# One transfer of 4864 bytes a partition per expert, with w2 in two chunks of 128 rows

**Profile.** The page is one execution under the profiler, slowest core; times in us unless marked ns, Lnnn a source line. Parts: engine busy times, 40 slices in busy tenths (PEclk is TensorE's granted clock), DMA queues, the critical chain, the costliest instruction groups (busy, mean ns, idle before and its releaser), DMA issues. The chain is left out here.

```text
span 962.1 us, 21445 instructions
## 1 busy us (share of the span) xinstructions
PE 795.3 (83%) x6384; PEld 494.9 (51%) x6384; DVE 564.4 (59%) x1200; ACT 415.2 (43%) x992; POOL 416.2 (43%) x407
## 2 busy tenths in 40 slices
PE   4889999999398878887993699999488788888893
PEld 4556566666254444443452477777354454444452
DVE  3355455555559356665736476776659256666635
ACT  2354344445031246665740355454132147665640
POOL 1032132323412437775730466465522527776630
PEclk9999999999779989999997899999789989999997
DMA  8200000000114929999304000000114929999305
GB/s 319 112 2 1 0 0 0 0 1 1 66 44 121 272 67 301 296 295 296 102 7 175 1 2 0 0 0 2 66 44 128 265 76 296 301 291 294 99 7 218
DMA packets 49229, 109.84 MB, mean 114 GB/s; under 512 B 9757, under 2 KB 14811, under 8 KB 48497
## 3 DMA queue, kind: packets, MB, share of 16 engines
q1 hardware_dynamic: 40112, 91.89, 31.4%
q0 software_dynamic: 9024, 16.82, 6.2%
HBM read 101.04 MB, written 15.47 MB: 121 GB/s over the span
## 5 line engine op out<-in xcount | busy, mean ns | idle before, releaser
L690 POOL TENSOR_TENSOR prob<-prob,rinv 128x512 f32<-128x512 f32 (+1 forms) x128 | 105.3, 826 | 188.7 <-DVE rinv L834 188.2
L1551 DVE COPY copied<-w 128x1216 f32 x188 | 145.9, 818 | 59.1 <-SPq L954 25.6
L1361 POOL DMA_INDIRECT y_rows<-y,dest x94 | 105.9, 1126 | 97.8 <-ACT y L1516 80.6
L1414 PE MATMUL banks<-w,xgT 128*32 x376 | 129.8, 468 | 19.3 <-DVE copied L1551 10.4
L1492 ACT ACTIVATE copied<-w 128x1216 f32 x94 | 114.1, 1217 | 63.6 <-SPq L954 36.1
L1419 PE MATMUL banks<-copied,xgT 128*32 128x352 f32 x1128 | 131.3, 468 | 0.0
L630 ACT ACTIVATE prob<-S,nmax 128x128 f32<-128x128 f32 (+1 forms) x256 | 105.2, 419 | 52.8 <-DVE nmax L828 52.0
L958 POOL DMA_INDIRECT xg<-xn_rows,ids x94 | 109.6, 1166 | 40.4 <-issue 25.3
L459 PE MATMUL S<-kT,qT 128*128 (+2 forms) x512 | 119.9, 344 | 6.1 <-ACT qT L609 4.5
L1448 PE MATMUL banks<-copied,hTs 96*32 96x256 f32 x1128 | 98.5, 381 | 0.0
L843 DVE COPY probT<-T 128x512 f32<-128x512 f32 (+1 forms) x128 | 70.3, 551 | 46.9 <-PE T L479 46.5
(11 more groups left out here) (187 smaller groups left out, 1367.8 us busy)
## 6 DMA issues: line engine op xcount, KB each, us to landing
w<-w_dram SPq DMA_DIRECT2D x120, 352.0 KB
w<-w_dram SPq DMA_DIRECT2D x120, 192.0 KB
w<-y_rows SPq DMA_DIRECT2D x16, 512.0 KB, 7.3
se_up<-se_up_dram SPq DMA_DIRECT2D x2, 1536.0 KB, 6.8
w_wq_nopeT<-wq_nopeT_dram SPq DMA_DIRECT2D x1, 2048.0 KB, 8.2
w_wo_a<-wo_a_dram SPq DMA_DIRECT2D x1, 2048.0 KB, 15.0
xn_rows<-xn SPq DMA_DIRECT2D x2, 1024.0 KB, 5.1
xg<-xn_rows,ids POOLq DMA_INDIRECT x94, 7.0
```

The lines of the kernel that those rows point to most:

```text
L690: pool.tensor_tensor(prob[:, p % 4, :, 0:w], prob[:, p % 4, :, 0:w], rinv[:, i, 2 * p:2 * p + 2].unsqueeze(2).broadcast_to([P, 2, w]), ALU ...
L1361: pool.indirect_dma_start(g["y_dram"], bass.IndirectOffsetOnAxis(ap=dest[:, k:k + 1].bitcast(U32), axis=0), y[:, k % YD, :], None, bounds_ ...
L1414: pe.matmul(G[p % 2][0:SLOT, s, 0:2 * INTER], xgT[:, p % 2, s, c, 0:SLOT], w[:, bass.ds(at[k], 1), c * 2 * INTER:(c + 1) * 2 * INTER].rear ...
L1551: last = dve.tensor_copy(copied[:, k % LANE_DEPTH, lane - 1, :], w[:, bass.ds(lane_entry(word, lane), 1), :].rearrange("p a n -> p (a n)"))
```

**Old kernel.**

- median of 3 runs: 965.15 us (962.87 to 965.62)
- profiled execution, span: 963.98 us, 962.1 us
- TensorE busy: 795.3 us (83%)
- VectorE, ScalarE, GpSimd busy: 564.4, 415.2, 416.2 us
- DMA: 109.84 MB, 49229 packets
- HBM read, written: 101.04 MB, 15.47 MB

**Computes.**

```python
gu = x @ se_gate_up_w.T                      # shared expert, 704 wide
shared = silu(gu[:, :704]) * gu[:, 704:] @ se_down_w.T
shared = shared * sigmoid(x @ shared_gate_w.T)
probs = softmax(x @ gate_w.T)                # 60 experts
weights, sel = top_k(probs, 4)
for e in range(60):                          # w13: (352, 256), w2: (256, 176)
    gu_e = x @ w13[e].T
    h = silu(gu_e[:, :176]) * gu_e[:, 176:]
    sparse += cw[:, e] * (h @ w2[e].T)
return shared + sparse
```

**Modification.** On the host w2's 176 rows are padded to 256, cut in two chunks of 128 and laid beside w13, so that each expert is one array of 128 partitions by 4864 bytes. One transfer loads it in the place of two. The second multiplication contracts over 128 rows for 96 in each chunk, and `h`, its transpose and the copy of that grow in the same way; the numbers beyond 176 are zero in both operands. The clearing of the ring's rows and VectorE's wait for it go.

```diff
--- before.py
+++ after.py
@@ -33,7 +33,7 @@
 NOPE, ROPE, VD, KVR = 128, 64, 128, 64
 HD = D // HEADS
 EXPERTS, TOP, INTER = 60, 4, 176
-IC = 96
+WIDE = 256
 SHARED_CHUNKS = 6
 SLOT = 32
 LANES = P // SLOT
@@ -935,7 +935,7 @@
 
             j = entry(r)
             whole = sum(entry(n) == j for n in range(E))
-            return 32 * (run * whole + sum(entry(n) == j for n in range(r + 1)))
+            return 16 * (run * whole + sum(entry(n) == j for n in range(r + 1)))
 
         def load_expert(sp, r):
 
@@ -945,8 +945,7 @@
                 sp.wait_ge(down_done, word & 63)
             e = word >> 6
             e.max_val = E - 1
-            sp.dma_start(w[:, j, 0:W13], a["w13"][bass.ds(e, 1)].rearrange("a p c n -> p (a c n)")).then_inc(w_loaded[j], 16)
-            sp.dma_start(w[0:IC, j, W13:W13 + W2], a["w2"][bass.ds(e, 1)].rearrange("a p c n -> p (a c n)")).then_inc(w_loaded[j], 16)
+            sp.dma_start(w[:, j, :], a["w13_w2"][bass.ds(e, 1)].rearrange("a p n -> p (a n)")).then_inc(w_loaded[j], 16)
 
         def confirm_expert(sp, r):
 
@@ -1053,8 +1052,6 @@
                     norm.gpsimd(pool, g)
                     pool.memset(xg[:, :, :], 0.0).then_inc(cleared, 1)
                     pool.wait_ge(cleared, 1)
-                    pool.memset(w[IC:P, :, W13:W13 + W2], 0.0).then_inc(cleared, 1)
-                    pool.wait_ge(cleared, 2)
 
                     def shared_h(n):
 
@@ -1188,7 +1185,6 @@
                         last = dve.max_index(best[:, t, :], top[:, t, :], lgs[:, t, :])
                     own(last)
                     own(dve.tensor_copy(bestf[:, :].rearrange("p (t k) -> p t k", t=NT), best[:, :, 0:K]))
-                    dve.wait_ge(cleared, 2)
                     own(dve.tensor_tensor(onehot[:, :, :], iota[:, 0:E].unsqueeze(1).broadcast_to([P, NT * K, E]),
                                           bestf[:, :].unsqueeze(2).broadcast_to([P, NT * K, E]), ALU.is_equal))
                     with nc.allow_low_precision(reason="a sum of 0 and 1"):
@@ -1285,8 +1281,8 @@
             xgT = sb("xgT", [P, 2, 2, DC, P])
             copied = sb("copied", [P, LANE_DEPTH, COPIED, W13 + W2])
             act_g = sb("act_g", [P, 2, INTER])
-            h = sb("h", [P, 2, 2 * IC])
-            hT = sb("hTs", [IC, 2, 2, P])
+            h = sb("h", [P, 2, WIDE])
+            hT = sb("hTs", [P, 2, 2, P])
             y = sb("y", [P, YD, D])
             h_cleared = sem("h_cleared")
             y_loaded = g["y_loaded"]
@@ -1429,7 +1425,7 @@
                         for s, k in enumerate(steps_of(p)):
                             for c in range(2):
                                 col = (s * 2 + c) * P
-                                last = pe.transpose(TH[0:IC, col:col + P], h[:, s, c * IC:(c + 1) * IC], g["ident"][:, :])
+                                last = pe.transpose(TH[:, col:col + P], h[:, s, c * P:(c + 1) * P], g["ident"][:, :])
                         last.then_inc(h_turned, 1)
 
                     def down(k):
@@ -1441,12 +1437,12 @@
                             pe.wait_ge(y_done, before_this + k - 1)
                         for c in range(2):
                             pe.matmul(Y[s][0:SLOT, 0:D], hT[:, s, c, 0:SLOT],
-                                      w[0:IC, bass.ds(at[k], 1), W13 + c * D:W13 + (c + 1) * D].rearrange("p a n -> p (a n)"),
+                                      w[:, bass.ds(at[k], 1), W13 + c * D:W13 + (c + 1) * D].rearrange("p a n -> p (a n)"),
                                       start=(c == 0), stop=(c == 1))
                             for lane in range(1, LANES):
                                 rows = slice(lane * SLOT, (lane + 1) * SLOT)
                                 last = pe.matmul(Y[s][rows, 0:D], hT[:, s, c, rows],
-                                                 copied[0:IC, k % LANE_DEPTH, lane - 1, W13 + c * D:W13 + (c + 1) * D],
+                                                 copied[:, k % LANE_DEPTH, lane - 1, W13 + c * D:W13 + (c + 1) * D],
                                                  start=(c == 0), stop=(c == 1),
                                                  tile_position=(0, lane * SLOT))
                         last.then_inc(down_done, 1)
@@ -1505,7 +1501,7 @@
                         if p >= 1:
                             act.wait_ge(down_done, through(p - 1) - before_this)
                         n = len(steps_of(p))
-                        act.activation(hT[:, 0:n, :, :], TH[0:IC, 0:n * 2 * P].rearrange("p (s c n) -> p s c n", s=n, c=2),
+                        act.activation(hT[:, 0:n, :, :], TH[:, 0:n * 2 * P].rearrange("p (s c n) -> p s c n", s=n, c=2),
                                        ACT.Copy).then_inc(hT_done, 1)
 
                     def copy_y(k):
@@ -1628,7 +1624,7 @@
     se_up[:, :, 0:704] = x["ffn_se_gate_up_w"].T.reshape(D, 2, 704)
     se_down = np.zeros((SHARED_CHUNKS * P, D), np.float32)
     se_down[0:704] = x["ffn_se_down_w"].T
-    w2 = np.zeros((EXPERTS, 2 * IC, D), np.float32)
+    w2 = np.zeros((EXPERTS, WIDE, D), np.float32)
     w2[:, 0:INTER] = x["ffn_w2"].transpose(0, 2, 1)
     wo_b = np.zeros((HEADS, 2 * HD, D), np.float32)
     wo_b[:, 0:HD] = x["attn_b_Wo"].T.reshape(HEADS, HD, D)
@@ -1660,8 +1656,9 @@
         "w_rot": _chunks(np.concatenate([x["attn_b_Wq"], x["attn_b_Wk"], x["attn_b_Wv"]]).T),
         "rope_b": np.stack([_rope(HD, float(HD) ** -0.5), _rope(HD, 1.0)], axis=2),
         "wo_b": wo_b.reshape(4, P, D).transpose(1, 0, 2),
-        "w13": x["ffn_w13"].transpose(0, 2, 1).reshape(EXPERTS, DC, P, 2 * INTER).transpose(0, 2, 1, 3),
-        "w2": w2.reshape(EXPERTS, 2, IC, D).transpose(0, 2, 1, 3),
+        "w13_w2": np.concatenate([
+            x["ffn_w13"].transpose(0, 2, 1).reshape(EXPERTS, DC, P, 2 * INTER).transpose(0, 2, 1, 3).reshape(EXPERTS, P, -1),
+            w2.reshape(EXPERTS, 2, P, D).transpose(0, 2, 1, 3).reshape(EXPERTS, P, -1)], axis=2),
     }
     arrays = {k: np.ascontiguousarray(v) for k, v in arrays.items()}
     nc = bacc.Bacc("TRN2", target_bir_lowering=False, num_devices=1)
```

**Effect.** Faster: a run takes 3.5% less time than it did.

The kernel after took 931.95 us (median of 4 runs, 930.79 to 934.93), beside 965.38 us of the kernel before on the same chip: a ratio of 0.9645, 95% interval 0.9585 to 0.9705. The profiled execution took 931.81 us, its span was 930.0 us for 962.1.

The account below looks back on a forecast made before the run. Two places were taken to matter: the layer norm heading each expert stage, and the stream of expert weights. From 965.2 us it took 13.4 for the clearing and 6 for late weights: 946 us, range 938 to 963.

Parts of the forecast that it names:

- The clearing, 13.4 us: Head of each expert stage: without GpSimd's clearing of ring rows, xn comes 6.7 us sooner, 13.4 us in all.
- The DMA rate: Stream of expert weights: rate rises from 295 to 350 to 400 GB/s, an expert taking 1.56 to 1.78 us.
- the reason put first: Expert weight loads: the 96-partition transfer, named before the rows of 2816 and 2048 bytes, as differing from the 405 GB/s loads.
- the prediction's rival: Expert weight stream: rate stays 295 GB/s, padding costs 9.8 us a stage, 971 us; slower was given 0.11.
- What the rate was worth in the steps, 6 us in the sum: Expert steps: late weights cost 3.8 us a stage, some 7 us in two; most comes back, 6 in the sum.
- Deeper matmuls and copies: TensorE's matmuls get deeper, 128 rows for 96, but not longer; the copies keep their size.

**Why the prediction had the direction right and the gain too small.**

**The main cause.** The prediction was 946 us, in a range of 938 to 963; the kernel took 931.95 us, 33 us less than the 965.38 before, and the saving came in two ways. A little more than half was the stream of expert weights: with w2's transfer over 96 partitions the 16 DMA engines were busy all the time and moved 274 GB/s in the filling of the ring (292 in another run with the same transfers) and some 296 in the steps; with every transfer over 128 partitions they moved 416 and 375 to 402 GB/s. With nothing changed in the kernel before but w2's transfer, padded from 96 to 128 partitions, it took 941.6 us and moved 377 GB/s in the steps. The rest was the clearing of ring rows on GpSimd, which held the layer norm's result xn back: with that alone moved behind the layer norm the kernel took 953.2 us. On that chip the kernel before took 967.4 us. The two savings add up to 0.042 of the time, each uncertain by 0.004 to 0.005, and the whole change brought 0.0355, interval 0.0295 to 0.0415, so they agree within what the runs resolve.

**The clearing, 13.4 us: right.** The prediction read from the timeline that one xn operation lasted 7.09 us against a median of 0.41 because GpSimd cleared at the same time, and that all of the stage follows from xn. It took 6.7 us a stage off. After the change the eight took 3.69 us instead of 10.38 in each stage, and the way from xn to the first expert matmul became 6.8 and 7.5 us shorter, 14.3 us in all; moving the clearing alone brought 14.2 us. The Trainium skill, page "SBUF — State Buffer", section "SBUF: two separate sides", says that VectorE and GpSimd share a pair of ports as an exclusive lock when VectorE's instruction runs in a mode that uses two ports (or reads two inputs from SBUF beside a GpSimd instruction that reads SBUF), and that whichever comes second "fully blocks" until the other's instruction ends. No row here shows the mode of the xn operations, but their times agree: an xn operation of 7.09 us beside a clearing of 6.95 us, and one of 1.44 us beside a clearing of 1.38 us.

**The DMA rate: right, and for the reason put first.** The prediction saw that the ring's 295 GB/s was low beside the 405 GB/s of loads of 128 partitions by 4096 bytes, and named two differences, the 96-partition transfer and the shorter rows. It was the first. In the kernel before, padding w2's transfer from 96 to 128 partitions, with the rows and the number of transfers left as they were, raised the steps' rate to 377 GB/s. Cut by columns into rows of 2816 and 2048 bytes over all 128 partitions, the kernel after took 928.5 us; cut by partitions into whole rows of 4864 bytes over 96 and 32 partitions, it took 1004.6 us at 248 GB/s in the filling, from the same array in DRAM. So row length, the number of transfers, and rows that are no power of two, by which the prediction's rival reached 971 us, did not matter in this range.

The same page of the Trainium skill, section "Door 1: The DMA port swizzle", says that partitions 0 to 63 are reached through 8 of 16 ports and 64 to 127 through the other 8. By that rule a transfer over partitions 0 to 95 gives half of the ports eight rows and half of them four, so the padding to 128 only fills ports that had less to do: by the rule it costs nothing, but it gains nothing either. The 27.2 GB/s a port that this page of the Trainium skill gives would make an estimate of 8 x 4864 / 27.2 = 1.43 us per expert for the kernels before and after alike. The traces show 1.50 us after and 2.03 us before, so the count of rows per port alone does not explain the slow case, and the measurement decides. Why 96 partitions are slow stays open: how their rows fall on the 16 engines was not measured.

**What the rate was worth in the steps, 6 us in the sum: mis-sized, it was 17.2 us.** This is the step that failed. The prediction took the slice with 281 TensorE matmuls in 24 us as the pace without weight waits, and counted as loss only what one other slice, with 237, lay below it: 3.8 us a stage. But every slice of the steps was fed by the same full DMA engines. The pace without loads stands where the loads have ended: 306 matmuls in the 24 us from 466.9 us on, at a DMA share of 0.10 (302 in the second stage). Against it the four slices from 360 to 456 us (280, 281, 276 and 237) had lost 150 matmuls, 150 / 306 x 24 = 11.8 us in one stage, three times the 3.8 us. Not all of that came back, since the steps are still loaded after the change: the step phases went from 146.8 and 147.0 us to 137.8 and 138.8 us, 9.0 and 8.2 us less. The gain was spread: in the second to fifth 24 us from the start of the first stage's steps TensorE did 280, 264, 263 and 248 matmuls before, and 300, 279, 295 and 296 after. The profile's chain of waits was no help here. It named DMA of weights for 4.5% of the span, all of it between 847 and 898 us at the last loads of the second stage, though in the first stage too the copies to the other lanes stood 26.5 us for weights (4.0 after the change).

**Deeper matmuls and copies: right.** The multiplications with w2 contract over 128 rows at a mean of 379 ns (380 before), those of the copied lanes at 380 (381 before), and the copies of weights keep their 0.8 us on VectorE and 1.2 us on ScalarE.

**One transfer in the place of two, the change's own headline: no part of the gain was found.** Beside the kernel with two 128-partition transfers (929.4 us) the one with a single transfer took 933.5 us on the same chip; the intervals overlap. What the change gained came with the padding of w2's rows, which also made the clearing needless.

**What to carry to other kernels.**

Where DMA is the limit, try to give every transfer all 128 partitions, if need be by zero rows in DRAM: here 12% more bytes came in a quarter less time. A full DMA share said nothing of it, since it was full at 248, 274 and 416 GB/s alike. Where the DMA engines are full throughout a stage, no slice of that stage shows the free pace; take it from where nothing is being loaded, and count the loss over the whole phase. Before a short chain on VectorE look at what GpSimd does at that moment: a clearing that is free a few microseconds later cost nearly its whole length (6.7 of 6.95 us) in front of the layer norm's last operation.

**What was not expected of the hardware.**

- The same rows ran at 248 GB/s in two transfers cut at partition 96, and at 416 in one, with the DMA engines' busy share at 1.03 and 1.02. Cut in two by columns, both parts over 128 partitions, they ran at 389 in the steps, where the cut at partition 96 ran at 273.
- One core filled its ring from DRAM at 416 GB/s. The Trainium skill, page "SBUF — State Buffer", section "A bandwidth-pool intuition that's wrong (but worth ruling out)", gives some 358 GB/s from HBM to a core, which is a stack's rate divided by two cores, and 436 GB/s as the limit of the DMA ports. This trace, with one core at work, stands above the first and below the second.
- SyncE issued the pairs of expert transfers one every 1.67 us in the filling, which at 608 KB caps the filling at 373 GB/s (347 and 350 were measured); with one issue per expert the interval was about 1.2 us.
